# Turning h back by block transposes and a scratch tensor in memory instead of by transposes on TensorE

### What is the reference?

```python
h      = einsum('bti,bio->bto', x, W[cat]) + b[cat][:, None, :]   # 64 x 64 x 256
logits = einsum('btd,ed->bte', h, gate_w)                         # 8 experts
top_val, top_idx = top_k(logits, 2)
top_w  = softmax(top_val)
y_all  = einsum('btd,edm->btem', h, We)                           # We: 8 x 256 x 256
out    = x + sum(take_along_axis(y_all, top_idx) * top_w)
```

### What does the change do?

From pair 4 on (BACKED = 4) h goes another way. VectorE's block transpose takes `ps_cond` itself to `h_blk` (each 32x32 block turned in its place), right after expert 0 of an even tile. ScalarE issues one DMA of `h_blk` (256 KB) to `h_dram`, a scratch tensor in memory with two halves, and after one exponential four DMAs of 64 KB that read it back with the blocks in their new places into `h_raw`. GpSimd adds the bias (`bias_sum`) and then subtracts as before. On these pairs `h_copy`, `back` and `cond_sum` are gone. Pairs 0 to 3 are as before.

```diff
+BACKED = 4
+        h_blk = sb("h_blk", [P, G, K, P // Q, Q])
+        h_raw = sb("h_raw", [P, G, K, P])
 @block.gpsimd
+            def bias_sum(g):
+                pool.wait_ge(hraw_in, 16 * P // Q * (g - BACKED + 1))
+                pool.wait_ge(pre_copied, 2)
+                nc.gpsimd.tensor_tensor(h_f[:].rearrange("p g k (b t) -> p (g k b) t", b=BT),
+                                        h_raw[:].rearrange("p g k (b t) -> p (g k b) t", b=BT),
+                                        bias_t[:, g * G:(g + 1) * G].rearrange("p g k b -> p (g k b)")
+                                        .unsqueeze(2).to_broadcast([P, G * K * BT, T]),
+                                        ALU.add).then_inc(hf_ok, 1)
             for step in range(1, GROUPS + G - 1):
+                g = tiles_of(step)[0]
+                if g >= BACKED:
+                    pool.wait_ge(hlo_ok, step)
+                    bias_sum(g)
                 h_low(step)
 @block.scalar
+            def h_blocks_out(g):
+                act.wait_ge(hblk_ok, g - BACKED + 1)
+                if g > BACKED + 1:
+                    act.wait_ge(hraw_in, 16 * P // Q * (g - BACKED - 1))
+                act.dma_start(h_dram[g % 2], h_blk[:].rearrange("p g k c j -> p (g k c j)")).then_inc(hblk_out, 16)
+            def h_blocks_in(g):
+                act.wait_ge(hblk_out, 16 * (g - BACKED + 1))
+                if g > BACKED:
+                    act.wait_ge(hf_ok, whole(g - 1))
+                rows = h_dram[g % 2].rearrange("(a i) (m c j) -> c i m a j", i=Q, c=P // Q, j=Q)
+                for c in range(P // Q):
+                    act.dma_start(h_raw[c * Q:(c + 1) * Q].rearrange("i g k (a j) -> i (g k) a j", j=Q),
+                                  rows[c]).then_inc(hraw_in, 16)
             for g in range(1, GROUPS):
                 if g + 1 < GROUPS:
                     h_high(whole(g + 1) - 1)
-                if g + 2 < GROUPS:
+                if BACKED <= g + 2 < GROUPS:
+                    h_blocks_out(g + 2)
+                elif g + 2 < GROUPS:
                     h_copy(whole(g + 2) - 1)
                 exp_second(g * G + 1)
+                if BACKED <= g + 2 < GROUPS:
+                    h_blocks_in(g + 2)
                 if g + 1 < GROUPS:
                     exp_second(g * G + 2)
 @block.vector
+            def h_blocks(g):
+                dve.wait_ge(conded, whole(g))
+                if g > BACKED:
+                    dve.wait_ge(hblk_out, 16 * (g - BACKED))
+                nc.vector.transpose(h_blk[:].rearrange("p g k c j -> p (g k c j)"),
+                                    ps_cond[:].rearrange("p g d -> p (g d)")).then_inc(hblk_ok, 1)
             for u in range(TILES):
                 add_expert(u, 0)
+                if u % G == 0 and BACKED <= u // G + 2 < GROUPS:
+                    h_blocks(u // G + 2)
                 add_expert(u, 1)
...
-                if u % G == 1 and u // G + 2 < GROUPS:
+                if u % G == 1 and u // G + 2 < BACKED:
                     cond_sum(whole(u // G + 2) - 1)
 @block.tensor
             def cond(step):
                 pe.wait_ge(xturn_ok, step + 1)
-                if step >= 1:
+                if g > BACKED:
+                    pe.wait_ge(hblk_ok, g - BACKED)
+                elif step >= 1:
                     pe.wait_ge(htok_ok, step)
...
                 if u % G == G - 1:
-                    if g + 1 < GROUPS:
+                    if g + 1 < BACKED:
                         back(whole(g + 1) - 1)
                     if g + 2 < GROUPS:
                         cond(whole(g + 2) - 1)
```

More of the change, by code:

```diff
@@ L19, with build @@
 Q = 32
-def build(nc, x, cat, W, bias, gate, We, out):
+BACKED = 4
+def build(nc, x, cat, W, bias, gate, We, h_dram, out):
     B, T, D = x.shape
@@ L115, in build @@
         backed = sem("backed")
+        hblk_ok = sem("hblk_ok")
+        hblk_out = sem("hblk_out")
+        hraw_in = sem("hraw_in")
         hf_ok = sem("hf_ok")
@@ L589 @@
     out = nc.dram_tensor("out_dram", x.shape, F32, kind="ExternalOutput").ap()
-    build(nc, *args, out)
+    h_dram = nc.dram_tensor("h_dram", (2, P, G * x.shape[2]), F32).ap()
+    build(nc, *args, h_dram, out)
     r = run(nc, [arrays], core_ids=[0])
```

### What does the profiler show before the change?

The page is one execution under the profiler, slowest core; times in us unless marked ns, Lnnn a source line. Parts: engine busy times, 40 slices in busy tenths (PEclk is TensorE's granted clock), DMA queues, the critical chain, the costliest instruction groups (busy, mean ns, idle before and its releaser), DMA issues.

```text
span 240.6 us, 4317 instructions
## 1 busy us (share of the span) xinstructions
PE 229.0 (95%) x1302; PEld 183.8 (76%) x1302; DVE 180.3 (75%) x614; ACT 35.8 (15%) x80; POOL 21.6 (9%) x24
## 2 busy tenths in 40 slices
PE   3598999999999999999999999999999999999994
PEld 2266767878788787878878787878878787888883
DVE  0428656968968696887868696896869688689885
ACT  3532222020020102020010202002010201001000
POOL 1001022010020202001020201002020200102000
PEclk9999999999999999999999999999999999999999
DMA  4997576727265562827356271736443250000001
GB/s 144 372 327 217 130 203 153 206 54 202 75 168 126 139 166 78 204 65 196 74 153 157 89 204 60 196 76 185 92 125 95 68 154 22 0 22 26 22 23 42
DMA packets 54280, 30.73 MB, mean 128 GB/s; under 512 B 27594, under 2 KB 54258, under 8 KB 54258
## 3 DMA queue, kind: packets, MB, share of 16 engines
q1 hardware_dynamic: 53602, 29.90, 45.3%
q10 hardware_dynamic: 656, 0.57, 0.7%
HBM read 26.26 MB, written 4.19 MB: 127 GB/s over the span
## 4 chain that ended last, share of the span: by engine, by line
PE 89%; DVE 4%; DMA 2%; issue 2%; SPq 1%; ACT 1%; POOL 1%; DVEq 0%
PE ps_exp L528 74%; PE ps_cond L497 12%; PE ps_back L509 3%; DMA we_f<-We_dram 2%; DVE acc L416 2%; POOL h_lo L233 1%; DVE we_lo L423 1%; DVE h_f L349 0%; ACT we_hi L284 0%; SPq L153 0%; SPq L157 0%; ACT h_hi L271 0%; PE ps_turn L484 0%; ACT x_turn L255 0%; SPq L158 0%
## 5 line engine op out<-in xcount | busy, mean ns | idle before, releaser
L416 DVE SCALAR_TENSOR_TENSOR acc<-ps_exp,wt,acc 128x256 f32<-128x256 f32 x224 | 106.8, 477 | 34.9 <-PE ps_exp L528 31.2
L528 PE MATMUL ps_exp<-we_hi,h_hi 128*128 128x512 f32 (+2 forms) x320 | 115.1, 360 | 3.0 <-issue 1.6
L528 PE MATMUL ps_exp<-we_lo,h_hi 128*128 128x512 f32 (+2 forms) x320 | 112.8, 352 | 0.0
L528 PE MATMUL ps_exp<-we_hi,h_lo 128*128 128x512 f32 (+2 forms) x320 | 112.2, 351 | 0.0
L528 PEld LDWEIGHTS ps_exp<-we_hi,h_hi 128*128 128x128 f32 x320 | 60.6, 189 | 18.3 <-issue 9.2
L528 PEld LDWEIGHTS ps_exp<-we_hi,h_lo 128*128 128x128 f32 x320 | 61.0, 191 | 8.7
L528 PEld LDWEIGHTS ps_exp<-we_lo,h_hi 128*128 128x128 f32 x320 | 60.7, 190 | 8.2
L233 POOL TENSOR_TENSOR h_lo<-h_f,h_hi 128x512 fp32r<-128x512 f32 (+1 forms) x16 | 20.6, 1290 | 197.1 <-ACT h_hi L271 197.1
L497 PE MATMUL ps_cond<-w_sb,x_turn 128*64 128x256 f32 x256 | 33.2, 402 | 0.2 <-DMA w_sb<-W_dram 0.2
L278 ACT ACTIVATE ex<-top 128x1 f32<-128x1 f32 x32 | 9.4, 294 | 143.0 <-DVE top L364 143.0
L497 PEld LDWEIGHTS ps_cond<-w_sb,x_turn 128*64 128x64 f32 x256 | 17.5, 141 | 10.5 <-issue 3.9
(11 more groups left out here) (31 smaller groups left out, 56.3 us busy)
## 6 DMA issues: line engine op xcount, KB each, us to landing
w_sb<-W_dram SPq DMA_DIRECT2D x63, 256.0 KB, 3.1
x_sb<-x_dram SPq DMA_DIRECT2D x32, 128.0 KB, 2.3
out_dram<-acc SPq DMA_DIRECT2D x32, 128.0 KB, 1.7
x_blk<-x_dram SPq DMA_DIRECT2D x48, 64.0 KB, 2.8
we_f<-We_dram SPq DMA_DIRECT2D x7, 256.0 KB, 4.5
w_sb<-W_dram ACTq DMA_DIRECT2D x1, 256.0 KB, 3.5
we_f<-We_dram ACTq DMA_DIRECT2D x1, 256.0 KB, 4.4
bias_sb<-bias_dram ACTq DMA_DIRECT2D x1, 32.0 KB
```

The lines of the kernel that those rows point to most:

```text
L416: nc.vector.scalar_tensor_tensor(out=acc[:, j, e % 2, :], in0=ps_exp[bank][:, at:at + D], scalar=wt[:, j, e:e + 1], in1=before, op0=ALU.mu ...
L528: last = nc.tensor.matmul(ps_exp[bank][:, 0:width], h[:, j, t, k, :], w[:, k, cols], start=(n == 1), stop=(n == 3 * K))
```

### How fast was the old version?

| | |
|---|---|
| median of 3 runs | 242.22 us (240.9 to 242.29) |
| time of the profiled execution | 242.39 us |
| its span, first to last instruction | 240.6 us |
| TensorE matmul busy | 229.0 us (95% of the span) |
| VectorE busy | 180.3 us (75%) |
| ScalarE busy | 35.8 us (15%) |
| GpSimd busy | 21.6 us (9%) |
| share of the 16 DMA engines, queue of SyncE | 45.3% |

### Did it help?

The edit saved 2.4% of the run time.

The changed kernel takes 236.43 us (median of 4 runs, 235.89 to 236.63) against 242.25 for the kernel before in the same comparison. The ratio is 0.9763, 95% interval 0.9733 to 0.9794, so it is 2.4% faster. The forecast was 237.1 us. The profiled execution took 236.63 us, with a span of 234.9.

A forecast was written before the change was run, and what follows sets the result against it. TensorE alone bounds the kernel, VectorE next with 1.7 us a pair to spare. 242.39 - 5.2 (11 x 0.44 + 0.36) = 237.2, less 0.17 for the runs' median: 237.1 us; range 234.9 to 240.5.

The forecast's parts named there:

- TensorE as the only bound: From 55 to 215 us the chain of waits lies on TensorE alone, 3.0% of it `back`.
- 0.44 us for each of 11 pairs: On TensorE, `cond` follows the last expert matmul by 0.21 us instead of 0.65 once `back` is gone.
- 0.36 us for the last pair: On TensorE, pair 15 has no `cond` behind it, so removing its `back` saves 0.36 us.
- The end of the range, 234.5: Fast end of the forecast's own range, 234.5 to 237.9 us, from 0.65 us saved a pair.
- The sum, 5.2 us: TensorE's whole saving from removing `back` in 12 pairs: 11 x 0.44 + 0.36 = 5.2 us.
- VectorE's total unchanged, its small instructions not stretched: VectorE swaps `cond_sum` (0.68 us) for a block transpose (0.70), staying at 11.6 us a pair; stretched small instructions would be wrong.
- the rival: GpSimd's new sum holds up VectorE's small instructions; slower from 1.7 us of standstill a pair, 247.9 us, chance 0.07.
- How much room VectorE has: VectorE needs 11.6 us of the new 13.3 us pair, leaving 1.7 us to spare.
- A GpSimd sum of twice the length costs 5.5 us (the rival's price): A 2.6 us GpSimd sum holding VectorE throughout makes a pair 14.2 us, +5.5 over 12 pairs: 247.9 us, chance 0.07.
- h's own way and ScalarE's queue: ScalarE's five DMA issues cost nothing, and `h_lo` is done 8 us before the experts' bank 0 needs it.
- The forecast's 135.5 for `h_lo`: Time at which GpSimd finishes `h_low`, after bias sum at 133.2, `h_high` (0.63 us) and `h_low` (1.3).
- The queue's loop: Loop through ScalarE's queue fits while landing plus issues stay under 9.3 us (rows 5.8); rival at twice: 265 us, chance 0.05.

The follow-up runs named there:

- experiments 1 and 2: Kernel before, `back` left out from pair 4 on, nothing added: 236.46 us; changed kernel, four transposes per pair put back on TensorE, stale data: 242.36 us.
- experiment 2: Changed kernel with the four transposes per pair put back on TensorE at their old place, of stale data and read by nobody: 242.36 us.
- experiment 4: Changed kernel with GpSimd making the bias sum of each pair three times, twice into a spare tile: 237.34 us.
- the first run of experiment 6: Changed kernel with VectorE turning `ps_cond` three times, twice into a spare tile: 238.74 us.
- experiment 6: Changed kernel, VectorE turning `ps_cond` three times: 238.74 us; five times: 254.29; five times with GpSimd's bias sum waiting for expert 0 of the next even tile: 239.93.

### Why the prediction came out

- **TensorE as the only bound.** Right: the chain from 55 to 210 us holds only TensorE, and experiments 1 and 2 give and take the whole gain with TensorE's instructions alone.
- **0.44 us for each of 11 pairs.** Right, 0.45 measured. The neighbours of the earlier trace rows were the right ones; the span of `back` itself (0.53, experiment 2) would have been too much, since `cond` behind expert matmuls starts later (0.20 us) than a matmul behind its like (0.12).
- **0.36 us for the last pair.** Mis-sized: 0.45 measured. `back` also delayed the matmul behind the next one: from the first matmul of 512 columns to the second it was 0.31 us behind `back` and is 0.23 now (209.84 to 210.07). I had counted only up to the first. (The end of the range, 234.5, should be 242.2 - 7.8 = 234.4.)
- **The sum, 5.2 us.** 5.4 measured in span less start. The medians differ by 5.8; the profiled start-up alone differs by 0.27 us between the two, and over all runs here it ranges from 23.6 to 25.7 us, more than the rest. The forecast, 237.1, lay 0.7 above the measured median.
- **VectorE's total unchanged, its small instructions not stretched.** Wrong, and this is the step that missed. The block transpose was sized well (0.707 us from PSUM, expected 0.70, `cond_sum` 0.68). But GpSimd's sum and subtraction now run beside VectorE's small instructions and hold them: 194.1 - 180.3 = 13.8 us, nearly all of it in these instructions, or 1.1 a pair. In the prediction it was a rival, with a standstill of up to GpSimd's own 1.3 us costing nothing; that part of it held, so the time came out regardless. There was luck in it: the rival counted the sum alone, and the subtraction holds VectorE too. Together they last 2.3 us, more than the 1.7 from which the prediction let the rival decide. The holds came to 1.1 us only because VectorE mostly runs into a GpSimd instruction that is partly over, or runs what is not held.
- **How much room VectorE has.** 1.7 us, worked out from its waits. In the last tiles of the runs in which VectorE is late it needs 5.19 us a tile; with the two block transposes at 0.6 each (their distance when queued) a pair would need 11.6. The run in which VectorE is the bound without a hold says a little less: 13.70 us with four transposes more, so 13.70 - 4 x 0.6 = 11.3, and a room of 2.0. With a hold of 1.1 some 0.9 remain. So 1.7 was 0.3 too small, on the safe side. It fits experiment 4, where a hold of 1.7 left the middle pairs at 13.30 and cost 1.2 us at the end, and the first run of experiment 6 (1.2 us of transposes and, by its rows, 0.9 of holds: at the edge).
- **A GpSimd sum of twice the length costs 5.5 us (the rival's price).** Mis-sized: a hold ends with the GpSimd instruction that caused it, and between two of them VectorE gets through. Three sums, 3.1 us of them, and the subtraction held VectorE 1.7 us a pair and not 3.1 and more. That is just the point from which the forecast let the rival decide, and the time rose by 0.9 us in the median and 1.2 in span less start. The full price shows when VectorE is the bound for other reasons: 14 us in experiment 6.
- **The Trainium skill on the shared ports** (SBUF — State Buffer, section SBUF: two separate sides) says that GpSimd's instructions and VectorE's with two SBUF inputs or in a two-port mode exclude each other for a whole instruction. The trace agrees: `both` (two SBUF inputs) ends within 0.02 us of GpSimd's, and `acc`, which reads PSUM, is not touched beside it. The cast, which has one SBUF input, ends within 0.03 us of GpSimd's; that it runs in a two-port mode no row shows.
- **h's own way and ScalarE's queue.** Right: `h_lo` is done at 133.03, and bank 0 of that pair is due at 128.60 + 13.30 = 141.9, so 8.9 us early; for the pair before it is 7.8 (8 forecast). The loads landed in 3.3 us instead of 2.8, the bias sum took 1.04 instead of 1.3, and nothing asked for either. (The forecast's 135.5 for `h_lo` is 0.4 above its own terms: 133.2 + 0.63 + 1.3 = 135.1.) The queue's loop fits even with twice the issues.

### What carries over to other kernels?

Where one engine alone is in the chain, the gain of work taken from it is the distance between the neighbours that remain, so look in the trace for the same two neighbours standing next to each other. Count how far the next engine can fall behind as well as how long it waits, and look at the last stage by itself, since a lag that the middle hides is paid there. Work moved to GpSimd took time from VectorE's small instructions and none from those that read PSUM. Place it beside the latter: the other place cost nothing here, but 14 us of 240 once VectorE was the bound.

### What did the hardware show beyond the forecast?

- A GpSimd instruction of 1.0 to 1.3 us stretched a VectorE instruction of 0.16 to 0.23 us on 128x8 or 128x2 to the end of its own; the cast, `first`, `second`, `both` and `wt` were hit, the sums that read PSUM and the block transpose out of PSUM were not. This has no exception in the twelve traces in which GpSimd makes the bias sum, if one takes the VectorE instructions that start at least 0.05 us behind a GpSimd instruction's start and 0.3 us before its end. All 75 casts, `first`, `second`, `both` and `wt` among them end 0.02 to 0.03 us behind GpSimd's. None of the 174 `acc` (0.44 to 0.49 us), of the 59 block transposes out of PSUM (0.67 to 0.72) and of the 95 instructions that look for the top values (0.18 at most) is stretched. Nor are three `den` and one `inv`, on 128x1, or the one block transpose out of SBUF.
- VectorE's block transpose of 128x512 f32 took 0.707 us out of PSUM and 0.702 out of SBUF.
- GpSimd's sum with a repeated bias operand took 1.04 us and its plain subtraction into f32r 1.29, on as many elements.
- DMAs of 128-byte runs issued from ScalarE beside SyncE's delayed those little: W landed in 3.4 us instead of 3.1, and the engines' mean share in the pair shown above is 0.76, just above the 60 to 75% forecast. Of that h's own 2289 packets are 18.1 points (by packets the forecast had 27 to 29); SyncE's queue went from 47.2 points for 3776 packets to 57.9 for 3958.
